# Four graph layers: features mapped before the sums, adjacency tiles stationary

### Which function is being tuned?

```python
h = relu(layernorm(x))                                  # layer 0: two SAGE steps
h = relu(h @ Ws1 + (segment_sum(h[src], dst) / deg) @ Wn1 + b1)
x = x + h @ Ws2 + (segment_sum(h[src], dst) / deg) @ Wn2 + b2
h = relu(layernorm(x))                                  # layer 1: edges both ways
o = leaky(h @ Ws.T + leaky((segment_sum(both ways) / deg_all) @ Wn.T))
x = x + o / max(norm(o), 1e-12)
h = relu(layernorm(x))                                  # layer 2: two edge types
msg = where(type == 0, h[src] @ Wd.T + bd, h[src] @ Wc.T + bc)
x = x + relu(segment_sum(msg, dst) + h @ Wself.T + bself)
x = x + attention_layer(relu(layernorm(x)))             # layer 3
```

### What does the change do?

Each layer maps the features first: `H` is transposed and multiplied by the weights beside each other (self and neighbour; for layer 2 control, data minus control, and self) into `WH`, and the mapped neighbour part is split into high and low f16 (`HL`). In the pass the 128x128 adjacency tile is stationary and the 128 mapped features stream, so PSUM holds the sums by destination, ready for the 1/degree scale. Only the first tiles of a layer are prepared ahead of its pass; norm, transpose, map and split of later tiles stand between the steps of the pass, a "quad" of four tiles or a unit of one or two tiles at a time. All steps are written out rather than looped. The f16 scales come from bounds worked out of the weights at the end of the first stage instead of maxima of the data. The edge lists are loaded as 112 and 15 partitions instead of 127. The core of the diff:

```diff
+LOADS = ((0, 112), (112, P - 1))
-                sp.dma_start(dsts[0:P - 1, :], a["dst"][0:body].rearrange("(p q) -> p q", q=EPP)).then_inc(s["dsts"], 16)
+                for lo, up in LOADS:
+                    sp.dma_start(dsts[lo:up, :], a["dst"][lo * EPP:up * EPP].rearrange("(p q) -> p q", q=EPP)).then_inc(s["dsts"], 16)
...
+                nc.vector.tensor_tensor(SQ[:, :, :], W[:, 0:9, :], W[:, 0:9, :], ALU.mult).then_inc(s["scales"], 1)
...
+                step(nc.vector.reduce_max(most[:, :], roots[:, :, :], axis=AX.X))
...
+                step(nc.vector.tensor_scalar(SC[:, :, 1], spans[:, :], 1.0 / 8192.0, None, ALU.mult))
+                step(nc.vector.reciprocal(SC[:, :, 0], SC[:, :, 1]))
+                for l, i in enumerate((1, 3, 5)):
+                    nc.vector.tensor_scalar(W[:, i, :], W[:, i, :], SC[:, l, 0:1], None, ALU.mult)
...
-                                for b in range(NBANK):
-                                    ins = nc.tensor.matmul(PA[:, b, 0:bank_cols(b)], src[:, bass.ds(k * P, P)], rows[:, b * BANK:b * BANK + bank_cols(b)],
-                                                           start=first, stop=last)
...
-                            ins = nc.tensor.matmul(mine, HT[:, at], w_of[w_self], start=True, stop=not typed)
...
-                                ins = nc.tensor.matmul(neigh, AG[:, at], w_of[w_neigh], start=True, stop=True)
...
+                    def drain(l):
+                        dve.wait_ge(passed, l)
+                        for g in range(BY_SCALAR, QUADS):
+                            nc.vector.tensor_tensor(quad(T1, g), bank_of(g).rearrange("p (t d) -> p t d", d=D), inner(RS[:, l - 1, quad_cols(g)], D), ALU.mult).then_inc(drained_v, 1)
...
+                        step(nc.vector.scalar_tensor_tensor(out=t2, in0=t1, scalar=SLOPE, in1=t1, op0=ALU.mult, op1=ALU.max))
+                        step(nc.vector.tensor_tensor(t1, t2, own(l, g), ALU.add))
+                        nc.vector.scalar_tensor_tensor(out=t2, in0=t1, scalar=SLOPE, in1=t1, op0=ALU.mult, op1=ALU.max).then_inc(leaked, 1)
+                        dve.wait_ge(rooted, 2 * g + 1)
...
+                    def lay_out(l, unit):
...
+                                nc.vector.tensor_tensor(WH[:, at, :, :], got, B[:, 2:5, :].unsqueeze(1), ALU.add).then_inc(laid_out, 1)
...
+                        dve.wait_ge(split_hi, u + 1)
+                        nc.vector.tensor_tensor(HL[1][:, at, ys, :], WH[:, at, ys, :], HL[0][:, at, ys, :], ALU.subtract).then_inc(split_lo, 1)
...
+                        for k in range(NT):
+                            if pairs:
+                                add(k + 1)
+                            lay_out(l, unit_at(l, k + 2))
+                            if k % QUAD == 0 and k // QUAD + 1 < QUADS:
+                                normalize(l, k // QUAD + 1)
+                            if k % QUAD == 2 and k // QUAD + 2 < QUADS:
+                                centre(l, k // QUAD + 2)
...
+                        if early:
+                            turn(l, unit_at(l, k + 2))
+                            pe.wait_ge(split_lo, units_to(l, k))
+                        if len(which) == 2:
+                            pe.wait_ge(paired, k + 1)
                         else:
+                            pe.wait_ge(loaded[slot], due)
+                        rows = halves(slot)[:, 0, :] if m.fast else AB[:, slot, :]
+                        for t in range(NT):
+                            block_of = rows[:, t * P:(t + 1) * P]
                             for part in range(m.parts):
+                                summand = HL[part][:, k, j, :] if m.fast else WH[:, k, j, :]
+                                ins = nc.tensor.matmul(to(t), block_of, summand, start=False, stop=False, skip_group_check=True)
+                            if early and t == NT // 2:
+                                map_to(l, unit_at(l, k + 2))
+                        ins.then_inc(used, 1)
```

More of the change, by code:

```diff
@@ L153, in program @@
     b_of = {n: B[:, i, :] for i, n in enumerate(BN)}
+    BB = sb(top, "BB", [P, 2, 2, D])
+    SC = sb(top, "SC", [P, 4, 2])
+    NORM_H = 11.4
     CH1 = CH + 1
@@ L431, in _ @@
                 nc.vector.tensor_scalar(flag[:, :], PDO[0:1, 64:65], float(E), None, ALU.is_equal)
+                nc.vector.memset(BB[:, :, 1, :], 0.0)
+                for l in range(2):
+                    nc.vector.tensor_copy(BB[:, l, 0, :], B[:, l, :])
+                nc.vector.tensor_reduce(spans[:, 0:1], B[:, 2:4, :].rearrange("p i d -> p (i d)"), axis=AX.X, op=ALU.max, apply_absolute_value=True)
+                step(nc.vector.scalar_tensor_tensor(out=reach2[:, :], in0=B[:, 0, :], scalar=-1.0, in1=B[:, 0, :], op0=ALU.mult, op1=ALU.max))
@@ new lines, in _ @@
+                dve.wait_ge(s["rooted"], 1)
+                step(nc.vector.tensor_tensor(reach[:, :], roots[:, 0, :], roots[:, 1, :], ALU.add))
+                step(nc.vector.scalar_tensor_tensor(out=reach[:, :], in0=reach[:, :], scalar=NORM_H, in1=reach2[:, :], op0=ALU.mult, op1=ALU.add))
+                step(nc.vector.tensor_tensor(reach2[:, :], reach[:, :], reach[:, :], ALU.mult))
+                nc.vector.reduce_sum(spans[:, 1:2], reach2[:, :], axis=AX.X).then_inc(s["scales"], 1)
+                step(nc.vector.reduce_max(most[:, :], roots[:, :, :], axis=AX.X))
@@ new lines, in _ @@
+                step(nc.vector.tensor_tensor(spans[:, 3:4], most[:, 6:7], most[:, 7:8], ALU.max))
+                nc.vector.tensor_scalar(bound[:, 0:1], most[:, 1:2], NORM_H, None, ALU.mult)
+                nc.vector.tensor_scalar(bound[:, 2:3], most[:, 5:6], NORM_H, None, ALU.mult)
+                nc.vector.scalar_tensor_tensor(out=bound[:, 3:4], in0=spans[:, 3:4], scalar=NORM_H, in1=spans[:, 0:1], op0=ALU.mult, op1=ALU.add)
+                dve.wait_ge(s["rooted"], 2)
+                step(nc.vector.tensor_tensor(bound[:, 1:2], spans[:, 2:3], most[:, 3:4], ALU.mult))
@@ L433, in _ @@
+                nc.vector.tensor_scalar(W[:, 6:8, :], W[:, 6:8, :], SC[:, 3, 0:1], None, ALU.mult)
+                nc.vector.tensor_scalar(B[:, 2:4, :], B[:, 2:4, :], SC[:, 3, 0:1], None, ALU.mult)
             @block.tensor
@@ L522, in _ @@
                 nc.tensor.matmul(PDO[0:1, 64:65], osum[:, :], ones[:, 0:1], start=True, stop=True).then_inc(s["found"], 1)
+                pe.wait_ge(s["scales"], 1)
+                squares = SQ[:, :, :].rearrange("p i d -> p (i d)")
+                for c in range(3):
+                    n = min(BANK, 9 * D - c * BANK)
+                    ins = nc.tensor.matmul(PW[:, c, 0:n], ones[:, :], squares[:, c * BANK:c * BANK + n], start=True, stop=True)
+                ins.then_inc(s["found"], 1)
             @block.scalar
@@ L560, in _ @@
                             flat(g, u)
-                act.wait_ge(s["inputs"], 64 + 16 * (len(WN) + len(BN) + 2))
+                act.wait_ge(s["inputs"], 96 + 16 * (len(WN) + len(BN) + 2))
+                act.wait_ge(s["found"], WTILES + 3)
+                nc.scalar.activation(roots[:, :, :].rearrange("p i d -> p (i d)"), PW[:, :, :].rearrange("p b n -> p (b n)")[:, 0:9 * D], ACT.Sqrt).then_inc(s["rooted"], 1)
+                act.wait_ge(s["scales"], 2)
+                nc.scalar.activation(spans[:, 2:3], spans[:, 1:2], ACT.Sqrt).then_inc(s["rooted"], 1)
     either = [sem(f"either{i}") for i in range(16)]
@@ new lines, in quad, with tiles_of, quad_cols, bank_of @@
+        def quad(v, g):
+            return v[:, g * QUAD:min((g + 1) * QUAD, NT), :]
+        def tiles_of(g):
+            return range(g * QUAD, min((g + 1) * QUAD, NT))
+        def quad_cols(g):
+            return slice(g * QUAD, min((g + 1) * QUAD, NT))
+        def bank_of(g):
+            return PA[:, g, 0:len(tiles_of(g)) * D]
+        def unit_at(l, t):
+            if t >= NT or t % SIZE[l]:
+                return None
+            return sum(UNITS_OF[:l]) + t // SIZE[l], range(t, min(t + SIZE[l], NT))
@@ new lines, in first_units, with units_to, quads_to, turns @@
+        def first_units(l):
+            return [unit_at(l, t) for t in range(0, 2, SIZE[l])]
+        def units_to(l, t):
+            return sum(UNITS_OF[:l]) + t // SIZE[l] + 1
+        def quads_to(l, t):
+            return l * QUADS + t // QUAD + 1
+        def turns(m):
+            out, due = [], [0] * SLOTS
+            for l in range(LAYERS):
+                for which, j in PASSES[m, l]:
+                    for k in range(NT):
+                        slot = len(out) % SLOTS
+                        due[slot] += 16 * len(which)
+                        out.append((l, which, j, k, due[slot]))
+            return out
@@ new lines, in halves, with _, program_of, drained @@
+        def halves(slot):
+            return AB[:, slot, :].bitcast(F16).rearrange("p (o n) -> p o n", o=2)
+        with nc.Block() as block:
+            @block.sync
+            def _(sp):
+                def program_of(sp, m):
```

(233 more changed lines are left out.)

379 lines of the change are left out of this document (65 added, 314 removed).

### What does the profiler show before the change?

One profiled execution on the slowest core, in us unless ns is written; L12 is line 12 of the kernel. 1 busy time (PEld: TensorE's weight loads), 2 busy tenths in 40 slices (PEclk: granted clock), 3 DMA queues, 4 the chain that ended last, 5 costly groups with the idle time before them and its releaser, 6 DMA issues. The chain is left out here.

```text
span 1806.4 us, 54177 instructions
## 1 busy us (share of the span) xinstructions
PE 1375.2 (76%) x24310; PEld 1140.7 (63%) x24310; DVE 1158.6 (64%) x1477; ACT 885.8 (49%) x1469; POOL 24.0 (1%) x36
## 2 busy tenths in 40 slices
PE   0467777289595666279994389999997899999993
PEld 0256667245344323244454389999997899999993
DVE  1789999601305543850016798887979988788782
ACT  0269888311202100320011367788785778888881
POOL 1300000000000000000000000000000000000000
PEclk9968888689798799689997699999999999999996
DMA  0349898665283596128850222233231222323221
GB/s 23 100 128 279 269 276 272 201 215 185 103 301 119 234 369 238 55 83 302 297 172 1 83 61 86 59 91 91 62 87 42 83 55 89 91 62 91 62 62 43
DMA packets 159482, 249.26 MB, mean 138 GB/s; under 512 B 15040, under 2 KB 130237, under 8 KB 159242
## 3 DMA queue, kind: packets, MB, share of 16 engines
q1 hardware_dynamic: 158826, 244.87, 41.6%
q0 software_dynamic: 416, 0.85, 0.2%
HBM read 182.04 MB, written 63.65 MB: 136 GB/s over the span
## 5 line engine op out<-in xcount | busy, mean ns | idle before, releaser
L1680 PE MATMUL fPN<-VAL,MA 128*128 128x66 bf16 x15000 | 670.8, 196 | 37.2 <-DVE MA L1581 35.3
L1506 ACT ACTIVATE MA<-AROW,UP 128x640 bf16<-128x640 f32 x750 | 563.6, 821 | 153.2 <-PE fPN L1684 148.2
L1680 PEld LDWEIGHTS fPN<-VAL,MA 128*128 128x128 f16 x15000 | 579.2, 99 | 45.2 <-DVE MA L1581 35.0
L1684 PE MATMUL fPN<-VAL,fAC 128*128 128x132 bf16 (+1 forms) x3750 | 440.6, 227 | 0.7 <-issue 0.7
L1102 PE MATMUL PA<-AB,HS 128*128 128x512 f16 x1750 | 353.8, 364 | 59.4 <-DVE AB L945 39.8
L1581 DVE TENSOR_TENSOR MA<-MA,fAC 128x2560 f16<-128x2560 bf16 x250 | 371.1, 1484 | 28.1 <-DMA fAC<-adj_sd_f 10.0
L1102 PEld LDWEIGHTS PA<-AB,HS 128*128 (+1 forms) x1750 | 162.6, 100 | 250.6 <-issue 61.1
L1684 PEld LDWEIGHTS fPN<-VAL,fAC 128*128 128x128 f16 x3750 | 252.7, 99 | 0.0
L1033 ACT ACTIVATE AG<-PA,SC 128x512 f32<-128x512 f32 (+1 forms) x16 | 8.4, 609 | 389.2 <-PE PZ L1114 389.2
L959 DVE TENSOR_SCALAR AG<-PA,SC 128x512 f32<-128x512 f32 x12 | 8.3, 744 | 277.8 <-PE PZ L1114 277.8
L540 ACT ACTIVATE SG<-PW 128x400 f16<-128x400 f32 x400 | 168.5, 546 | 32.7 <-PE PW L466 32.7
(11 more groups left out here) (223 smaller groups left out, 927.9 us busy)
## 6 DMA issues: line engine op xcount, KB each, us to landing
AB<-adj_sd_f SPq DMA_DIRECT2D x100, 800.0 KB, 4.4
adj_ds_f<-SDS SPq DMA_DIRECT2D x25, 800.0 KB, 8.7
AB<-adj_ds_f SPq DMA_DIRECT2D x25, 800.0 KB, 8.1
AB<-adj_t_f SPq DMA_DIRECT2D x25, 800.0 KB, 4.4
fAC<-adj_sd_f SPq DMA_DIRECT2D x125, 160.0 KB, 2.2
fAC<-adj_ds_f SPq DMA_DIRECT2D x125, 160.0 KB, 2.2
adj_sd_f<-SG SPq DMA_DIRECT2D x12, 1600.0 KB, 7.6
adj_t_f<-SG SPq DMA_DIRECT2D x12, 1600.0 KB, 13.4
```

What stands on the lines that cost most here:

```text
L1506: ins = nc.scalar.activation(MA[:, k % SLOTS, h, :].bitcast(BF16), AROW[:, n % 2, h, :], ACT.Relu, bias=UP[:, w, h, k:k + 1], scale=LIFT)
L1680: nc.tensor.matmul(PN[:, bank, h * 2 * CH1:(h + 1) * 2 * CH1].rearrange("p (i n) -> p i n", i=2), MA[:, slot, h, here], pair, start=False, ...
L1684: ins = nc.tensor.matmul(PN[:, bank, 2 * SIDE:2 * SIDE + wide], AC[:, slot, here], VAL[part][:, at, SIDE:SIDE + wide], start=False, stop=F ...
```

### How long did it take before?

| what | us |
| --- | --- |
| median of three runs | 1824.39 |
| the profiled execution: its own time, and its span | 1808.23, 1806.4 |
| first stage ends (last VectorE instruction) | 336.2 |
| layers 0 to 2: first instruction of the first norm, last dense product | 344.2, 948.2 |
| pass of layer 0, first step: TensorE from, to | 368.6, 438.6 |
| pass of layer 0, second step | 482.7, 553.3 |
| pass of layer 1 (`sd` and `ds` added) | 603.3, 713.2 |
| both passes of layer 2 | 794.1, 932.8 |
| one vector instruction on 128x640 f32 (norm, bias, sums) | 0.81 to 0.83 |
| the scalar engine's 128x128 f32 scaling, 25 of them | 7.0 |
| a small vector step (128x25) at the end of the first stage | 0.18 to 0.32 |
| TensorE busy over the span, VectorE, ScalarE | 76%, 64%, 49% |

### What was expected?

In the layers TensorE was taken to bound each pass, except layer 1's, paced by transfers. Layers 55 us less, scales 8 us more and edge loads 3 us less gave 50 us faster, 1774 us, between 1735 and 1815.

### Faster or slower?

Change in run time: -3.9%.

The changed kernel takes 1752.03 us (median of four runs, 1751.07 to 1755.34) against 1822.99 us of the kernel before on the same chip: 0.961 of its time, 95% interval 0.959 to 0.963. That is 71 us less; 50 were forecast, and the time lies inside the stated range.

What follows compares the result with a forecast made beforehand.

Steps and rivals of the forecast that it cites:

- the layers: Layers with preparation moved into the passes: 549 us, 55 less, with 475 us of passes and 74 between them and in starts.
- the scales: f16 scales worked out of the weights: some 25 dependent small steps, adding 8 us.
- the edge loads: Edge lists loaded in split form: may return 3 us.
- The stretches between: Between the passes, one quad's chain and the drain stay: 10, 11, 16, 22 and 10, with 5 of starts, 74 us.
- Layer 1's pass: Pass of layer 1, paced by transfers before at 110 us for 40 MB: 118 us after the change.
- Layer 2's pass over `sd`: Layer 2's `sd` pass: 110 us, because VectorE's work and round trips to ScalarE hold its tiles back at times.
- The strongest way to the other side: Passes outside layer 1: exposed weight loads add some 37 us to each of four, about 1920 us; slower overall given 0.11.

### Why was the prediction right on the time and missed where half of it comes from?

The forecast was 50 us faster, to 1774 us; 71 us and 1752 were measured, inside the range. It had three terms: the layers, the scales and the edge loads.

The layers, forecast 55 us shorter at 549 us: 49.5 us shorter at 558.3 (49.7 by a second profile of the kernel before). The reasoning held. The products of a pass cost the same when 128 columns stream past each adjacency tile as with long rows (55.8 ns a product, some 70 us for a pass with nothing else in it, against 70.6 before), so the weight loads hide; and the norm, transpose, map and split moved under them: the stretches between passes shrank from 219 to 56 us, while the passes grew from 389 to 502. That the overlap carries it was shown by taking it out: with every tile prepared ahead of its pass the kernel took 1985 us (one run), and the bare passes, 71 us each, were no shorter than those of before. What mapping first would bring with whole layers prepared at a time was not measured.

Inside that term three sizes were off and partly cancelled. The stretches between were put at 74 us and measured 56. Layer 1's pass, put at 118, took 124. Layer 2's pass over `sd`, put at 110 us, took 136: it had been counted as vector work that is now and then late, and it was one seven-microsecond piece of vector work. ScalarE waited for it with a square that stands in its program ahead of the copy that TensorE needed: six waits of TensorE of up to 6.7 us, 35 us in all. Cut into three pieces, the same work let the pass take 113 us and the kernel 1727.

The scales from the weights, forecast 8 us: 10.4 us, from 299.6 to 310.0, of which 4.2 are a wait of VectorE for products, a table load and one square root over 1152 columns.

The split edge loads, forecast 3 us without a row behind the figure: this is the step that failed. It is the term that was mis-sized, and it measured 37. With the lists loaded as 127 partitions again the changed kernel took 1789.3 us, 37 more. In the kernel before, three lists of 389 KB came at 26 GB/s one behind another, VectorE waited 17 and 29 us for them, and the whole first stage hung behind it. The first slice of the page before (VectorE busy for about a tenth of it, 23 GB/s) pointed there; the timeline of the first 60 us, from which the prediction took nothing, has it in two waits.

So the cause of the 71 us is twofold, in nearly equal parts: the edge loads, 37 us, and the layers net of their scales, 34 to 37 us (with the loads as 127 partitions the changed kernel took 1789.3 us; the kernel before took 1823.0 beside the changed kernel and 1826.4 beside this one). The layers net of their scales had been put at 47. With 3 us from the edge loads the time would have been some 1786 us (an estimate: 1752 and the missing 34), inside the range too but above the 1774 forecast; that the kernel came out faster than forecast is owed to the term that was missed. The strongest way to the other side, weight loads that do not hide and add some 37 us to each of four passes, did not come about.

The first profile of the kernel before misleads on one point: its 1808 us is below every timed run of it, and its layer 3 would have made the change seem to lose 22 us there (854.5 us from layer 3 to the end, against 876.1). In a second profile of the same kernel, at 1829 us, layer 3's dense products ran at the lower clock as in the changed kernel, and that stretch took 873.0 us.

### What carries over to other kernels?

Look at the first load of a kernel as hard as at its inner loop: here lists cut as 127 partitions came at 26 GB/s, cut as 112 and 15 at peaks of 351 to 389, and the difference was worth 37 us. When work is moved under a stream of products, look for the longest single piece on each engine between two things that TensorE needs, and cut it: here that brought 25 us with the sum of the work unchanged. And before a difference between two profiles is explained, see that each profile's own time agrees with its kernel's median.

### What did the runs show of the hardware?

The granted clock can fall to its lower level, 1.2 GHz, while TensorE has no gap at all, and stay there. In the changed kernel layer 3's dense f32 products (128 and 8 columns in turn) began at a clock of 1.00, behind a pause of 2 us; 2 us later it stood at 0.50, with TensorE busy for 5.00 of 5 us, and over the next 40 us it stayed there with TensorE busy for 39.1 of them. A group of them, for five tiles, took 4.27 us in seven of eight profiles of this case. In the eighth, the first profile of the kernel before, the same code ran at 0.99 to 1.00 and took 2.23 us. With 240 products put into TensorE's idle stretch ahead, the clock was at 1.00 when layer 3's transposes began; it fell to 0.50 all the same, and the kernel took 1751.5 us. The stretch is worth some 20 us; runs of the kernel before with only its edge loads split lay between 1762 and 1790 us, which fits, though only a run of 1787 us, with 4.27 us a group, was profiled. What decides between the two levels there stays open.
